# Local attention: the output projection moved to pairs of tiles in fp32r products

## The diff under test

- `project_out` takes two tiles at once and one half of the output columns per step: 12 fp32r products of 256 columns (4 row groups x 3 parts), with `wo` split into `wo_hi`, `wo_lo` once a phase and the normed output `OT` split by ScalarE (`OT_hi`) and GpSimd (`OT_lo`, behind the queries' power). It works on tiles two to three steps older than before; the last pair is done behind the last step.
- The queries and keys are no longer copied to `QR`: VectorE rotates them from PSUM, and ScalarE squares them after the rotation. The next `project` waits for both.
- GpSimd's `stage` stands ahead of the rotation's sum, not behind it.
- ScalarE, not VectorE, copies the mask, once in four steps.

```diff
@@ TensorE
 def project(t, r, first):
...
                 if c < 2:
+                    pe.wait_ge(rot_done, W(4, t - 1, 2 * c + 2))
                     pe.wait_ge(sq_done, W(1, t - 1, 1))
...
-    def project_out(t, r):
-        pe.wait_ge(o_normed, W(1, t, 1))
-        for c in range(KD):
-            for k in range(4):
-                last = mm(banks[:, 7, c * P:(c + 1) * P], wo_sb[:, k, c * P:(c + 1) * P], OT[:, k, :],
-                          start=(k == 0), stop=(k == 3))
+    def project_out(t, c, pair):
+        pe.wait_ge(o_low, W(1, t, 2))
+        i = 0
+        for k in range(4):
+            for w, o in ((wo_hi, OT_hi), (wo_hi, OT_lo), (wo_lo, OT_hi)):
+                last = mm(banks[:, 7, c * 2 * P:(c + 1) * 2 * P], w[:, k, c * P:(c + 1) * P], o[pair][:, :, k, :],
+                          start=(i == 0), stop=(i == 11))
+                i += 1
         last.then_inc(wo_ready, 1)
...
-        if de:
-            project_out(s - 2, (r + 2) % 4)
+        if de and (t0 is None or t0 >= 4):
+            pe.wait_ge(o_normed, W(1, s - 2, 1))
+            project_out(s - 4 - r % 2, r % 2, r // 2)
...
+    pe.wait_ge(wo_low, p + 1)          # before step 0
...
+    for c in range(KD):                # behind the last step
+        pe.wait_ge(x_added, W(1, NT - 4 + c, 1) + 1)
+        project_out(NT - 2, c, 1)
@@ ScalarE
+    nc.scalar.activation(wo_hi, wo_sb, ACT.Copy).then_inc(wo_high, 1)
+    act.wait_ge(wq_low, p * 3 + 3)
 def step(s, r, a, bc, de, t0=None):
-        if a:
-            for c in range(2):
-                act.wait_ge(qkv_ready, W(3, s, c + 1))
...
-                nc.scalar.activation(QR[:, c * INNER:(c + 1) * INNER], banks[:, c, :], ACT.Copy).then_inc(qk_raw, 1)
...
         if a:
-            (Square of banks 0 and 1)
             act.wait_ge(qkv_ready, W(3, s, 3))
             nc.scalar.activation(V[:, r, :], banks[:, 2, :], ACT.Copy).then_inc(v_saved, 1)
             stage(s + 1, (r + 1) % 2)
+            (in one step of four: the copy of the mask to MC)
+            act.wait_ge(rot_done, W(4, s, 4))
+            (Square of banks 0 and 1)
+        if de:
+            act.wait_ge(o_normed, W(1, s - 2, 1))
+            if t0 is None or t0 >= 6:
+                act.wait_ge(wo_ready, W(1, s - 4, 0))
+            nc.scalar.activation(OT_hi[r // 2 ^ 1][:, r % 2], OT, ACT.Copy).then_inc(o_high, 1)
@@ VectorE
 def rotate(t, r, c, first):
-        dve.wait_ge(qk_raw, W(2, t, c + 1))
+        dve.wait_ge(qkv_ready, W(3, t, c + 1))
...
-        raw = QR[:, c * INNER:(c + 1) * INNER]
+        raw = banks[:, c, :]
...
+        if t0 != 2:
+            dve.wait_ge(o_low, W(1, t2 - 1, 1))
         tt(OT.rearrange("p k n -> p (k n)"), banks[:, 7, :], RT, ALU.mult).then_inc(o_normed, 1)
...
-        (XB = bank 7 + XA for one tile, both halves of the columns)
+        if de and (t0 is None or t0 >= 4):
+            x_add(s - 4 - r % 2, r % 2)    # for two tiles, one half of the columns
@@ GpSimd
 def step(s, r, a, bc, de, t0=None):
         if a:
+            stage(s + 1, (r + 1) % 2)
             pool.wait_ge(rot_done, W(4, s, 4))
...
             gt(QK, T1, T2, ALU.add).then_inc(qk_sum, 1)
-            stage(s + 1, (r + 1) % 2)
...
             gt(RN[:, r % 2, 0:8], SSc[:, 0:8], half_neg[:, 0:8], ALU.pow).then_inc(rn_done, 1)
+        if de:
+            wait_alone(pool, o_high, W(1, s - 2, 1))
+            gt(OT_lo[r // 2 ^ 1][:, r % 2]..., OT..., OT_hi[r // 2 ^ 1][:, r % 2]..., ALU.subtract).then_inc(o_low, 1)
...
+    gt(wo_lo, wo_sb, wo_hi.bitcast(F32), ALU.subtract).then_inc(wo_low, 1)    # before step 0
```

More of the change, by code:

```diff
@@ L111, in macaron @@
             pass
+        OUTS = 2 * INNER
+        with nc.sbuf_tensor("outs", [P, 3, OUTS], F32R) as outs:
+            pass
         layer_space = ctx.enter_context(nc.sbuf_tensor("layer_space", [P, SHARED_BY_LAYER], F32))
@@ L159, in macaron @@
         T2 = cut.take(2 * INNER)
-        QR = cut.take(2 * INNER)
+        out_lo1 = placed("out_lo1", cut.at, OUTS)
+        cut.at += OUTS
+        OT_hi, OT_lo = ([z.rearrange("p (t k n) -> p t k n", t=2, n=P) for z in zs] for zs in ((outs[:, 0], outs[:, 1]), (outs[:, 2], out_lo1)))
         SQ = cut.take(2 * INNER)
@@ L181, in macaron @@
         RT = cut.take(INNER)
+        wo_hi, wo_lo = (placed(f"wo_{part}", cut.at + i * (INNER // P) * D, INNER // P * D).rearrange("p (k n) -> p k n", n=D)
+                        for i, part in enumerate(("hi", "lo")))
+        cut.at += 2 * (INNER // P) * D
         LOCAL = SPACE - SHARED_BY_LAYER
@@ L287, in macaron @@
         rot_done = sem("rot_done")
-        qk_raw = sem("qk_raw")
         sq_done = sem("sq_done")
@@ L311, in macaron @@
         o_normed = sem("o_normed")
+        wo_high = sem("wo_high")
+        wo_low = sem("wo_low")
+        o_high = sem("o_high")
+        o_low = sem("o_low")
         wo_ready = sem("wo_ready")
@@ L835, in values @@
                     if not first:
-                        pe.wait_ge(x_added, W(1, t - 1, 1))
+                        pe.wait_ge(x_added, W(1, t - 3, 1))
                     pe.wait_ge(v_saved, W(1, t, 1))
@@ L881, in step @@
                         turn_r(s - 2)
-                        values(s - 2, (r + 2) % 4, t0 == 2)
+                        values(s - 2, (r + 2) % 4, t0 is not None and t0 <= 4)
                     if bc:
                         scores(s - 1, de)
-                    if de:
-                        project_out(s - 2, (r + 2) % 4)
+                    if de and (t0 is None or t0 >= 4):
+                        pe.wait_ge(o_normed, W(1, s - 2, 1))
+                        project_out(s - 4 - r % 2, r % 2, r // 2)
                 pe.wait_ge(attn_w, p * 16 * 9 + 16 * 9)
                 pe.wait_ge(kv_zero, p * 2 + 2)
+                pe.wait_ge(wo_low, p + 1)
                 for s in range(4):
@@ L1211, in local @@
                         stage(0, 0)
+                nc.scalar.activation(wo_hi, wo_sb, ACT.Copy).then_inc(wo_high, 1)
+                act.wait_ge(wq_low, p * 3 + 3)
                 def step(s, r, a, bc, de, t0=None):
-                    if a:
-                        for c in range(2):
-                            act.wait_ge(qkv_ready, W(3, s, c + 1))
-                            if t0 != 0:
-                                act.wait_ge(rot_done, W(4, s - 1, 2 * c + 2))
-                            nc.scalar.activation(QR[:, c * INNER:(c + 1) * INNER], banks[:, c, :], ACT.Copy).then_inc(qk_raw, 1)
                     if de:
@@ L1232, in step @@
                     if a:
-                        if t0 != 0:
-                            act.wait_ge(ss_done, W(4, s - 1, 3))
-                        nc.scalar.activation(SQ.rearrange("p (b n) -> p b n", b=2), banks[:, 0:2, :], ACT.Square).then_inc(sq_done, 1)
                         act.wait_ge(qkv_ready, W(3, s, 3))
@@ L1239, in step @@
                             stage(s + 1, (r + 1) % 2)
+                        if bc and r == 1 and (t0 is None or t0 >= 4):
+                            off = C_FIRST - (C_FIRST - C_EVEN) * (((s - 1) % WPB + WPB - 1) // WPB)
+                            act.wait_ge(s_max, W(8, s - 2, 8))
+                            nc.scalar.activation(MC, const[:, ds(off, 2 * P)], ACT.Copy).then_inc(mask_set, 1)
+                        act.wait_ge(rot_done, W(4, s, 4))
+                        if t0 != 0:
+                            act.wait_ge(ss_done, W(4, s - 1, 3))
+                        nc.scalar.activation(SQ.rearrange("p (b n) -> p b n", b=2), banks[:, 0:2, :], ACT.Square).then_inc(sq_done, 1)
+                    if de:
[3 more added lines that the diff above has]
+                        nc.scalar.activation(OT_hi[r // 2 ^ 1][:, r % 2], OT, ACT.Copy).then_inc(o_high, 1)
                     if bc:
@@ L1475, in rotate, with x_add @@
                        ALU.mult).then_inc(rot_done, 1)
+                def x_add(t, c):
+                    dve.wait_ge(wo_ready, W(1, t + c, 1))
+                    cols = ds(tok(t) + 1, 2 * P)
+                    tt(XB[:, c, cols], banks[:, 7, c * 2 * P:(c + 1) * 2 * P], XA[:, c, cols], ALU.add).then_inc(x_added, 1)
                 def step(s, r, a, bc, de, t0=None):
@@ L1502, in step @@
                         if r == 1 and t0 is None:
-                            off = C_FIRST - (C_FIRST - C_EVEN) * ((t1 % WPB + WPB - 1) // WPB)
-                            cp(MC, const[:, ds(off, 2 * P)]).then_inc(mask_set, 1)
                             dve.wait_ge(mask_set, p * (NT // 4 - 1) + t1 // 4)
@@ L1535, in step @@
                             nc.vector.tensor_scalar(SSc[:, cols], SS[:, cols], 1e-24, None, ALU.max).then_inc(ss_done, 1)
[L1536 to L1540, removed]
+                    if de and (t0 is None or t0 >= 4):
+                        x_add(s - 4 - r % 2, r % 2)
                 dve.wait_ge(attn_w, p * 16 * 9 + 16 * 9)
@@ L1557, in local @@
                 step(NT + 1, 1, False, False, True)
+                for c in range(KD):
```

(11 more changed lines are left out.)

## The program it belongs to

```python
h = shift_token(x)
q, k, v = split(h @ wqkv)            # 8 heads of 64, 512 columns each
q = l2norm(q) * qs
k = l2norm(k) * ksc
q, k = rotary_xpos(q, k)
o = local_attention(q, k, v)         # windows of 128, each sees itself and the one before
x = x + o @ wo                       # 512 -> 256 columns
```

## Baseline

| | before |
| --- | --- |
| median of three runs | 4215.02 us (4212.32 to 4219.51) |
| profiled execution | 4210.16 us, span 4208.4 us |
| PE busy / DVE / ACT / POOL, share of the span | 91% / 67% / 59% / 32% |
| granted TensorE clock, mean of the span | 0.961 |
| granted TensorE clock, every stretch shown between 120 and 520 us | 1.00 |
| TensorE's listed waits from 150 to 500 us (about 27 steps of the first phase) | one kind, 5.1 us in all |
| ACT copy of 128x512 float32 from PSUM (L1226) | 0.60 us |
| POOL product of 128x512 float32 (L1777) | 1.05 us |
| POOL sum of 128x1024 float32 (L1767) | 2.36 us |
| DVE product of 128x512 from SBUF (L1471), and from PSUM (L1500) | 0.68, 0.69 us |
| DVE sum of 128x256 at the end of a step (L1539) | 0.42 us |

### One profiled run, no edit

One profiled execution on the slowest core, in us unless ns is written; L12 is line 12 of the kernel. 1 busy time (PEld: TensorE's weight loads), 2 busy tenths in 40 slices (PEclk: granted clock), 3 DMA queues, 4 the chain that ended last, 5 costly groups with the idle time before them and its releaser, 6 DMA issues. The chain is left out here.

```text
span 4208.4 us, 81841 instructions
## 1 busy us (share of the span) xinstructions
PE 3831.9 (91%) x26448; PEld 2746.5 (65%) x26448; DVE 2800.0 (67%) x6360; ACT 2475.7 (59%) x4925; POOL 1350.1 (32%) x1202
## 2 busy tenths in 40 slices
PE   5999989899979768999999999969998898999797
PEld 4888867788867543444444444348887777888675
DVE  3788845688855537777777677248886457888554
ACT  2777744577754222666666666737776445777442
POOL 1555511355531122111111111025554104555211
PEclk8999999999989986999999999999999999999899
DMA  4000010000000100000000000020000100000002
GB/s 141 1 0 0 0 49 0 15 1 0 0 8 0 43 0 3 3 4 4 3 4 3 4 3 3 1 95 1 0 0 7 42 0 15 0 0 0 8 0 80
DMA packets 43297, 57.00 MB, mean 14 GB/s; under 512 B 19824, under 2 KB 35008, under 8 KB 42304
## 3 DMA queue, kind: packets, MB, share of 16 engines
q1 hardware_dynamic: 43072, 54.16, 3.8%
HBM read 39.98 MB, written 12.59 MB: 12 GB/s over the span
## 5 line engine op out<-in xcount | busy, mean ns | idle before, releaser
L1677 DVE TENSOR_REDUCE arena<-banks 128x1 f32<-128x512 f32 (+3 forms) x1280 | 719.1, 606 | 309.3 <-PE banks L1060 156.2
L1245 ACT ACTIVATE local_space<-local_space 128x256 f32<-128x256 f32 x1024 | 601.3, 589 | 363.3 <-DVE local_space L1525 363.3
L1372 ACT ACTIVATE arena<-banks 128x1024 f32<-128x1024 f32 (+3 forms) x640 | 553.8, 894 | 278.0 <-PE banks L1108 145.8
L1060 PE MATMUL banks<-arena 96*128 96x512 bf16 (+3 forms) x1280 | 426.1, 367 | 39.7 <-ACT arena L1358 19.5
L1767 POOL TENSOR_TENSOR local_space<-local_space 128x1024 f32<-128x1024 f32 x128 | 301.9, 2358 | 355.7 <-DVE local_space L1472 355.7
L801 PE MATMUL banks<-wq_hi,ht_hi 128*128 128x512 f32 x768 | 318.5, 415 | 60.5 <-POOL ht_lo L1760 60.5
L1060 PEld LDWEIGHTS banks<-arena 96*128 96x128 bf16 x1280 | 116.4, 98 | 364.6 <-DVE arena L1677 194.0
L1108 PE MATMUL banks<-arena 108*128 108x512 bf16 (+3 forms) x1280 | 351.9, 349 | 1.6 <-ACT arena L1372 1.2
L1773 POOL TENSOR_TENSOR local_space<-local_space,half_neg 128x8 f32<-128x8 f32 x128 | 211.0, 1648 | 394.6 <-DVE local_space L1535 380.3
L1590 DVE SCALAR_TENSOR_TENSOR local_space<-banks,layer_space,local_space 128x512 f32<-128x512 f32 (+1 forms) x192 | 143.9, 749 | 290.4 <-ACT local_space L1293 182.9
L1520 DVE CUSTOM_DVE_ANT_0 local_space<-banks,const 128x256 f32<-128x256 f32 x800 | 291.9, 421 | 45.6 <-PE banks L862 43.9
(11 more groups left out here) (164 smaller groups left out, 8192.3 us busy)
## 6 DMA issues: line engine op xcount, KB each, us to landing
resid<-XB SPq DMA_DIRECT2D x2, 4098.0 KB, 12.4
layer_space<-in_tables SPq DMA_DIRECT2D x4, 2048.0 KB, 15.7
layer_space<-in_L_ffn_wqkv SPq DMA_DIRECT2D x4, 1536.0 KB, 10.8
XB<-resid SPq DMA_DIRECT2D x12, 512.0 KB, 7.6
layer_space<-in_L_ffn_w SPq DMA_DIRECT2D x8, 640.0 KB
arena<-in_L_attn_x SPq DMA_DIRECT2D x8, 512.0 KB, 4.9
out<-arena SPq DMA_DIRECT2D x8, 512.0 KB, 3.0
XB<-resid SPq DMA_DIRECT2D x4, 513.0 KB, 5.7
```

The source lines that it names most:

```text
L1060: last = mm(bank[:, 0:w], QT[own][0:KS, h, (4 * qb + r) * P:(4 * qb + r + 1) * P], KTc[own][0:KS, h, kc * BLK:kc * BLK + w], start=True, s ...
L1245: nc.scalar.activation(S[:, h, :], S[:, h, :], ACT.Exp, bias=NMX[:, h:h + 1], scale=RN[:, rn, h:h + 1], accum_out=SUM[:, h:h + 1]).then_in ...
L1372: nc.scalar.activation(PR[:, t % 2, 2 * hp:2 * hp + 2, 0:w], banks[:, 2 * hp:2 * hp + 2, 0:w], ACT.Exp, scale=CSCALE).then_inc(e_done, 1)
L1677: nc.vector.reduce_max(MXP[qb % 2][:, r * HG + h, kc:kc + 1], banks[:, bank_of(kind, it), 0:w], AX.X).then_inc(s1_max, 1)
```

## Forecast, written ahead of the run

The prediction took TensorE to set the pace in steady steps of 13.0 us. It summed 54 us from the output projection, 8 gained and 20 lost at phase edges to 42 us, giving 4173 us, between 4150 and 4198.

## On the chip

The kernel now needs 1.7% less time.

The changed kernel takes 4136.95 us (median of four runs, 4135.94 to 4143.79) where the kernel before takes 4214.58 us on the same chip (4212.32 to 4219.51): a ratio of 0.9825, 95% interval 0.9806 to 0.9845, or 78 us faster. The prediction was 4173 us.

The account below looks back on a forecast made before the run.

Parts of the forecast that it names:

- The sum of 42 us: Whole kernel: 54 us from the output projection plus 8 gained minus 20 lost at the phase edges.
- TensorE's shorter output projection: Local attention steps: 12 products of 256 columns take 1.36 us, not 1.81, saving 0.45 us a step, 54 us in all.
- the edges: Starts and ends of four phases: about 8 us gained by staging sooner, 20 lost with the end and remains of the start.
- That step: Steady local attention step of 13.0 us: TensorE's seven pieces follow without a listed wait, so TensorE's savings are the kernel's.
- the third projection's wait for the low part: Edges of a phase: staging sooner removes most of TensorE's 2.26 us wait, some 2 us.
- The split of the output weights: Ahead of step 0: delays the first projection by about 4 us, mostly hidden behind VectorE's scaling of the tables.
- The end: End of a phase: a product of 2.05 us becomes a copy, subtraction and three serial products, 3.5 us more.
- The way to the other side: Steady steps: the scores-exponentials-VectorE chain takes over, stretching steps by 0.2 us; about 4250 us; chance of slower 0.07.
- room on the other engines: Steady steps: ScalarE idles 2.40 us, VectorE waits 0.88 us, GpSimd is busy a third; its new work takes 1.05 us.

## Review

### Why the prediction was right on the direction and short on the size

The kernel became 78 us faster, 4136.95 us where 4173 with a range of 4150 to 4198 had been forecast. The direction held. The sum of 42 us had three terms: 54 from TensorE's shorter output projection, 8 gained and 20 lost at the edges of the phases. In the traces the first gave 37 us and the edges, forecast at -12, gave 2 to 3; a gain of 27 us that the sum didn't have at all made the difference. The two misses within the sum, 17 us one way and 15 the other, cancel; that the sum without the missing term comes so close to 42 is luck.

**The main cause of the gap is a stall in every fourth step that the prediction read as nothing.** It said that the pieces of TensorE's work follow one another without a listed wait in a step of 13.0 us. That step failed, and so the mask copy, which the change moves to ScalarE, got no term in the sum. Three steps in four take 13.02 us, the fourth 13.96. There are seven such steps in each of four phases, and 28 x 0.94 = 26 us in all (27 in the traces, between the kernel before and the changed one with its old output projection). VectorE copied the mask there, and the copy took 1.55 us, because GpSimd's sum of the rotation held it: all 28 copies end 0.15 to 0.16 us after the sum, and where the copy started sooner within the sum, 0.14 us behind its start in the changed kernel with the copy put back, it grew to 2.38 us and still ended there. What comes behind the copy starts late, the maxima over the scores, then ScalarE's exponentials (ScalarE idles 3.76 us before them, where it idles 2.40 in a usual step), until TensorE waits for ScalarE. Moving this one copy to ScalarE, where it takes 0.42 us, in the otherwise unchanged kernel gave 22 us (ratio 0.9947) and made all steps of 13.96 us into 13.0. Putting it back on VectorE in the changed kernel cost 42 us by the ratios (39 by the spans of the traces) and lengthened every fourth step from 12.66 to 14.1 us.

The evidence was in the list of TensorE's waits, 5.1 us over 350 us of a phase. That is little in sum, but it was one wait of 0.7 us in each of seven steps of the same kind, and the listed wait is less than such a step loses: the transposes of queries and keys, which wait there, begin 2.62 us after the transposes of the weights begin (172.45 to 175.07 us), where a usual step has 1.75.

**The saving on TensorE was sized 0.45 us a step and is 0.36.** A product of 256 columns was put at half of 0.23 us and follows its neighbour by 0.117, which is right; but the output projection came to 1.53 us and not 1.36, mostly because its first two products take 0.34 us and not 0.23. The projection behind it gained 0.09 us: its second product now follows the first by 0.23 us, where it was 0.32. In 26 steps of four phases that is 37 us, where the prediction counted 54 over 30 steps. With the edges of the phases the pairs are worth 27 us in all: with the output projection put back to float32, tile by tile, the rest of the change still ran at a ratio of 0.9890, where the whole has 0.9825.

**Staging sooner gave more than was expected, in a wait that the prediction didn't name.** The change moves GpSimd's `stage`, which makes the low part of the next tile's input, ahead of the rotation's sum. The prediction put 2 us a phase on the third projection's wait for the low part, and that fell from 2.26 to 0.33 us. The second projection waited for the low part as well, 5.3 to 6.3 us in the four phases, and waits only for ScalarE now: 3.3 to 4.1 us with the change but the old output projection, 2.0 to 2.1 with all of it. Without the pairs the first five steps of a phase take 60.5 us and not 63.8, 3.3 less, or 13 in four phases, where 8 had been forecast. The rotation from PSUM alone gives nothing there (64.5), nor does the moved mask (64.2), so the order of staging is what remains, though it wasn't run alone.

**The edges of the phases were forecast to lose 12 us and gained 2 to 3.** The split of the output weights was said to delay the first projection by about 4 us, mostly hidden. The size was right and the hiding was not: with the old output projection, which needs no split, the first projection starts 4.4 us sooner than in the changed kernel. (The other 1.3 of the 5.7 us are not the split's; this distance has the work between the phases in it and moved by -2.1 to 4.0 us also where the mask alone was moved.) But the pairs shorten the first five steps by 4.7 us, so that they cost nothing at the start: two of these steps, without an output projection now, take 12.0 us where they took 13.8 and 13.0, and TensorE's clock is at half, 0.50, for 3.0 to 9.4 us of the five and not for 7.3 to 12.4. How much of the 4.7 us is the clock's stays open. The end was forecast 3.5 us longer. In the first phase, where the clock is 1.00 through the end in both kernels, it grew from 36.0 to 40.0 us, so that term was about right; the mean of four phases is only 1.6, since the kernel before ran up to 13.6 us of its later ends at 0.50, the changed one 3.4. In four phases the pairs lose 10 us at the edges (27 in all, where the 26 steps give 37), nearly all of it at the ends; 20 had been forecast.

**The way to the other side did not come about, and its argument pointed at the real gain.** The prediction saw room on the other engines for what is moved to them, and that held: GpSimd's new subtraction takes 1.27 us, where 1.05 had been put, and the trace lists no wait of TensorE in the steady steps. But it gave the chain from scores through exponentials only half a microsecond to spare and feared that it would take over. It had already taken over in one step of four of the kernel before. The change shortened it twice: by the mask, and by ScalarE's two copies to `QR`, which stood in its middle. Taking these out of the kernel before, with the square moved behind the rotation and nothing else, gave 15 us (ratio 0.9965) and brought the long steps from 13.96 to 13.3 or 13.4 us, with the mask copy as slow as ever. The two gains overlap: with both in, the long steps can't be shorter than the others, so their sum of 37 us is not to be had from the stall's 26.

In the traces the parts give 66 to 67 us (37 and 27 in the 26 steps of four phases, 2 to 3 net at the edges). The medians lie 78 us apart; the profiled execution of after was 7 us above its median and that of before 4 below, and no part of the change was found behind that rest.

### What to carry to other kernels

Read step lengths one by one before calling a step typical: a wait that is small in sum but comes once in a fixed number of steps can start at one instruction, and the length of that instruction beside its undisturbed kind hints at how much can be won. An instruction of VectorE that is longer than its shape explains, and ends with one of GpSimd's, is worth trying on ScalarE even where VectorE has idle time. Compare the start and the end of a phase only with the granted clock beside them. A wait that grows on one engine may be shortened on another: look for work in the chain that nobody needs yet.

### What the runs showed of the hardware

An instruction of VectorE that reads only SBUF can be held by one of GpSimd's until its end: a copy of 128x256 took 1.54 to 1.56 us when it came 0.95 to 0.97 us after a sum of 2.35 us had begun, and 2.12 to 2.38 us when it came 0.14 to 0.40 us after. In its two-input form, 0.95 us after, it took 1.69 us. Multiplying PSUM by SBUF was not: in the same step VectorE's product at 164.70 us took its usual 0.69 us within the sum.

The mask copy is not the only one that is held. VectorE's copy of 128x512 from SBUF to SBUF (L1486), in the chain behind the exponentials, takes 0.43 us alone, in the last step of each phase, but 0.51 to 1.07 us in the 124 other steps, and there it ends 0.28 us after GpSimd's product of 128x512:

```profile
305.00 1.04 POOL L1777 TENSOR_TENSOR local_space<-local_space 128x512 f32<-128x512 f32 x1
...
305.77 0.55 DVE L1486 COPY local_space<-local_space 128x512 f32<-128x512 f32 x1 [0.19 <-DVE local_space L1481]
...
529.71 0.43 DVE L1486 COPY local_space<-local_space 128x512 f32<-128x512 f32 x1
```

The changed kernel still has this copy, held in the same way (0.50 to 0.78 us); no run moved it, so what it costs there, if anything, is not shown.

Not all of GpSimd's listed time holds VectorE. In the kernel before, a two-input product with both inputs in SBUF took its usual 0.68 us inside GpSimd's power:

```profile
306.00 1.82 POOL L1779 TENSOR_TENSOR local_space<-local_space,half_neg 128x8 f32<-128x8 f32 x1
...
307.14 0.68 DVE L1471 TENSOR_TENSOR local_space<-local_space,layer_space 128x512 f32<-128x512 f32 x1
```

The power has 8 columns, the sum 1024; which part of its 1.82 us can hold VectorE, if any, wasn't measured.
